# Normalised rows of six layer norms: which engine writes them

**Profile.** The page is one execution under the profiler, slowest core; times in us unless marked ns, Lnnn a source line. Parts: engine busy times, 40 slices in busy tenths (PEclk is TensorE's granted clock), DMA queues, the critical chain, the costliest instruction groups (busy, mean ns, idle before and its releaser), DMA issues. The chain is left out here.

```text
span 767.8 us, 15932 instructions; the slowest of 8 cores (754.3 to 767.8 us)
## 1 busy us (share of the span) xinstructions
PE 604.7 (79%) x6260; PEld 403.8 (53%) x6260; DVE 486.8 (63%) x1105; ACT 378.2 (49%) x1116; POOL 167.2 (22%) x231
## 2 busy tenths in 40 slices
PE   0878899976867889899999897875877878776855
PEld 0655666655444455565565574453454554445543
DVE  0635677765785786476566566774894587497432
ACT  0243777763422343673663763343656635564522
POOL 0102121101014404205215100331331242242000
PEclk9978999996987998999999998997998987899997
DMA  8900000000000000000000000020020002002000
GB/s 187 325 11 1 2 2 2 3 1 1 1 1 0 1 1 1 2 3 1 1 2 1 2 2 1 1 49 1 1 49 2 2 0 49 1 3 49 15 1 14
DMA packets 6072, 15.20 MB, mean 20 GB/s; under 512 B 941, under 2 KB 3373, under 8 KB 5486
## 3 DMA queue, kind: packets, MB, share of 16 engines
q1 hardware_dynamic: 5998, 14.18, 6.8%
HBM read 9.99 MB, written 0.52 MB: 14 GB/s over the span
## 5 line engine op out<-in xcount | busy, mean ns | idle before, releaser
L838 ACT ACTIVATE s_probs<-ps,s_nm 128x128 f32<-128x128 f32 (+3 forms) x384 | 179.8, 479 | 77.5 <-DVE s_nm L1123 66.4
L1123 DVE TENSOR_REDUCE s_nm<-ps 128x1 f32<-128x384 f32 (+3 forms) x256 | 112.8, 482 | 45.4 <-PE ps L490 45.3
L486 PE MATMUL ps<-s_k,s_q 64*128 64x384 f32 (+3 forms) x512 | 102.9, 492 | 2.8 <-ACT s_q L898 1.5
L572 PE MATMUL ps<-s_turn,s_v 128*32 128x128 f32 (+1 forms) x1280 | 94.4, 287 | 12.4 <-DVE s_turn L1140 9.5
L1140 DVE COPY s_turn<-ps 128x512 f32<-128x512 f32 (+1 forms) x112 | 68.5, 611 | 55.3 <-PE ps L527 53.5
L527 PE MATMUL ps<-ident,s_probs 64*128 64x64 f32 x1536 | 73.8, 233 | 30.2 <-ACT s_probs L838 29.9
L527 PEld LDWEIGHTS ps<-ident,s_probs 64*128 64x128 f32 x1536 | 59.3, 142 | 63.1 <-issue 59.9
L858 ACT COPY s_turn<-ps 128x512 f32<-128x512 f32 (+1 forms) x112 | 58.8, 525 | 52.0 <-PE ps L527 51.2
L572 PEld LDWEIGHTS ps<-s_turn,s_v 128*32 128x32 f32 (+1 forms) x1280 | 69.2, 127 | 24.8 <-ACT s_turn L858 11.1
L838 ACT ACTIVATION_READ_ACCUMULATOR s_probs<-ps,s_nm 128x1 f32 x384 | 79.7, 208 | 0.0
L1006 POOL TENSOR_TENSOR s_o<-s_turn 128x256 f32<-128x256 f32 x64 | 48.8, 785 | 83.8 <-DVE s_turn L1180 83.6
(11 more groups left out here) (165 smaller groups left out, 977.9 us busy)
## 6 DMA issues: line engine op xcount, KB each, us to landing
s_o<-s_v SPq DMA_DIRECT2D x4, 512.0 KB, 4.4
w1qkv<-in_w1qkv_dram SPq DMA_DIRECT2D x1, 1536.0 KB, 10.3
wqkv<-in_wqkv_dram SPq DMA_DIRECT2D x1, 1536.0 KB, 14.6
s_o<-s_v SPq DMA_DIRECT2D x4, 384.0 KB, 5.7
s_o<-in_wmod_dram SPq DMA_DIRECT2D x2, 384.0 KB, 5.7
gw<-in_gw_dram SPq DMA_DIRECT2D x1, 682.0 KB, 17.3
s_k<-in_masks_dram SPq DMA_DIRECT2D x1, 544.0 KB, 7.2
s_x<-in_x_dram SPq DMA_DIRECT2D x2, 256.0 KB, 8.8
```

What stands on the lines that cost most here:

```text
L486: pe.matmul(st.bank(e)[:, at:at + n], st.q[half, to_q, qt * P:(qt + 1) * P], st.k[half, tile, 0:n], start=True, stop=False)
L572: ins = pe.matmul(st.bank(2)[rows:rows + A.out, qt * P:(qt + 1) * P], v, part, start=(kt == 0), stop=(kt == qt))
L838: ins = act.activation(st.probs[:, 2 * (k % 2) + e, at:at + width], st.bank(e)[:, at:at + width], ACT.Exp, bias=st.nm[:, col:col + 1], acc ...
L1123: ins = dve.tensor_reduce(st.nm[:, col:col + 1], st.bank(e)[:, at:at + n], AX.X, ALU.max, negate=True)
```

**Starting point.**

| what | before |
|---|---|
| time, median of 3 runs | 766.44 us (766.26 to 768.59) |
| the profiled execution: its own time / span of the slowest core | 769.6 us / 767.8 us |
| PE (matmul) busy | 604.7 us, 79% of the span |
| DVE busy | 486.8 us, 63%, 1105 instructions |
| ACT busy | 378.2 us, 49% |
| POOL busy | 167.2 us, 22%, 231 instructions |
| POOL L966 waiting for the statistics of DVE | 77.8 us in 11 waits |
| DVE L1075 waiting for the roots of POOL | 7.6 us in 10 waits |
| PE L467 waiting for DVE L1075 | 7.2 us in 4 waits |

**Computes.**

```python
def _layernorm(x, axis=-1, eps=1e-05):
    m = jnp.mean(x, axis=axis, keepdims=True)
    v = jnp.var(x, axis=axis, keepdims=True)
    return (x - m) / jnp.sqrt(v + eps)

def shift_token(t):                      # the second half of the features comes from the token before
    t1, t2 = jnp.split(t, 2, axis=-1)
    t2 = jnp.pad(t2, ((0, 0), (1, 0), (0, 0)))[:, :-1]
    return jnp.concatenate([t1, t2], axis=-1)

h = _layernorm(x) * (1 + ca) + sa        # norm 0
x = x + ga * differential_attention(h)
h = _layernorm(x) * (1 + cb) + sb        # norm 1
x = x + gb * gated_ffn(h)
h = _layernorm(x) * (1 + ca) + sa        # norm 2 (second modulation)
x = x + ga * rotary_attention(h)
h = _layernorm(x) * (1 + cb) + sb        # norm 3
for l in range(2):                       # a transformer inside: local attention, then a feed-forward
    h = h + local_attention(shift_token(h) @ wqkv[l]) @ wo[l]
    g = _layernorm(shift_token(h)) * ln_g[l] + ln_b[l]      # norms 4 and 5
    a, b = jnp.split(g @ w1[l] + b1[l], 2, axis=-1)
    h = h + (a * gelu(b)) @ w2[l] + b2[l]
x = x + gb * h
```

**Change tried.** For all six norms POOL, right behind the power, writes the normalised rows that have an SBUF source: the 4 whole tiles of 128 features in norms 0 to 3, the 4 halves of 64 features in norms 4 and 5. DVE writes only the 4 halves that come from PSUM in norms 4 and 5. All count on the same semaphore xhat, so what waits for tmp waits as before. In norm 3 POOL waits for x_ready as DVE does ahead of the statistics.

```diff
@@ pool_rstd
             pool.tensor_tensor(st.rstd[:, :], st.var[:, :], mhalf[:, :].to_broadcast([P, NT]), ALU.pow).then_inc(st.rstd_step.sem, 1)
+            pool.wait_ge(st.rstd_step.sem, st.rstd_step.at(2, n))
+            if n == 3:
+                pool.wait_ge(st.x_ready.sem, st.x_ready.at(1, 3))
+            src, part = (st.y, slice(0, 64)) if n >= 4 else (st.x, slice(0, D))
+            for t in range(NT):
+                pool.tensor_scalar(st.tmp[:, t, part], src[:, t, part], st.mv[:, t, 0:1], st.rstd[:, t:t + 1], ALU.subtract, ALU.mult).then_inc(st.xhat.sem, 1)
@@ dve_xhat
         def dve_xhat(dve, st, n, src, moved=None):
+            if moved is None:
+                return
             dve.wait_ge(st.rstd_step.sem, st.rstd_step.at(2, n))
             halves = ((slice(0, D), src),) if moved is None else ((slice(0, 64), src[:, :, 0:64]), (slice(64, D), moved))
             for t in range(NT):
-                for part, w in halves:
+                for part, w in halves[1:]:
                     dve.tensor_scalar(st.tmp[:, t, part], w[:, t, :], st.mv[:, t, 0:1], st.rstd[:, t:t + 1], ALU.subtract, ALU.mult).then_inc(st.xhat.sem, 1)
```

**Forecast.** It took the late stages to be bound by a chain from PE to DVE, ACT and back. Shifted norms 3 us plus DVE's queue 1 to 4 us gave 4 to 7 us off, less collisions: 762 us, range 757.5 to 767.

**After the run.** New time over old: 1.0215, so slower.

| | before | after |
|---|---|---|
| time, median | 766.39 us (766.26 to 768.59, 4 runs) | 783.08 us (781.48 to 785.59, 4 runs) |
| ratio | | 1.0215, 95% interval 1.0193 to 1.0238: slower, by about 2% |
| profiled execution, own time / span of its slowest core | 769.6 / 767.8 us | 782.5 / 780.6 us |
| span, median of the 8 cores | 757.8 us | 776.4 us |
| PE busy, median of the 8 cores | 595.6 us | 605.5 us |

The kernel became 16.7 us slower. The page before is that of core 3, the page after that of core 7, each the slowest of its execution.

A forecast was written before the change was run, and what follows sets the result against it.

The forecast's parts named there:

- the price of a piece on POOL: POOL's writing of normalised rows: a one-input operation near 300 ns for 128 elements, near 230 ns for 64.
- The path of the norm itself stays as it is: Whole-tile norms: POOL's four pieces take about 1.2 us, about as much as DVE's four at 343 ns each.
- POOL's rotations for the other stream start later: POOL's list: rotations for the other stream start about 1.2 us later where they stand behind a norm.
- Each shifted norm gets about 1 us shorter: Shifted norms: POOL's four halves end with DVE's four after about 1 us; three norms on the chain, 3 us.
- What is gained there is DVE's queue: Whole-tile norms: DVE loses 32 pieces (11 us) and 7.6 us idle; PE takes most back, leaving 1 to 4 us.
- The strongest way to the other side: POOL needs 600 ns or more per piece: whole-tile norms 1.2 us longer, shifted 0.4 us, rotations late; near 769 us.

**Why the prediction was wrong.**

The main cause of the measured outcome: POOL needs 792 ns for one whole tile of 128 x 128 (subtract and multiply with two scalars per row) where DVE needs 343 ns, and the four of a norm stand between the root and what reads the rows: 3.12 us in place of 1.11 us, in each of the eight whole-tile norms (four norms, two streams). When pieces of the same cost were added to the kernel before, with nothing but the wait for them put on the path and DVE still writing all rows, it took 781.33 us against 766.17 us, nearly the change's 783.08 us against 766.39 us. With the same POOL work and no wait for it the cores at a mean granted clock of 0.92 or more took 763.4 us against 761.0 us. POOL's occupation is worth 2.4 us by that, and 6.7 us by single profiled executions; the wait is worth the rest, most of the loss.

- The step that failed is the price of a piece on POOL: "A one-input operation of 128 elements should then lie near 300 ns, one of 64 near 230 ns". Measured 792 and 579 ns. I had bounded the price from a POOL copy of 512 elements (611 ns) and a two-input operation of 4 elements (287 ns), neither of which does two arithmetic steps with a scalar per row over many elements. From 64 to 128 elements the operation grows by 213 ns, 3.3 ns for each, where POOL's two-input additions before grew from 785 ns at 256 elements to 1264 ns at 512, 1.9 ns for each, and the copy needs 1.2 ns for each even with its fixed part counted in. "One input" was taken for cheap, and the two arithmetic steps and the scalars were left out; which of these makes the piece dear was not tested.
- "The path of the norm itself stays as it is" in the whole-tile norms fell with it. Eight norms times 2.0 us are 16 us on the paths. In six of the eight the first reader of the rows came about 2 us later; in the other two it comes about 5 us behind the root in any case, and nothing changed. PE's idle time at its transposes grew by 6.8 us, and DVE got 7.9 us of new waits in norm 3; each such wait stops an in-order list that serves both streams.
- That POOL's rotations for the other stream start later, which the prediction named, is so, but by the four dearer pieces and not by 1.2 us: at norm 1 of the second stream PE's wait for a rotated tile of the first went from 1.9 to 5.1 us, and to 5.2 us also where nobody waited for the pieces. It is the visible part of what POOL's occupation costs.
- "Each shifted norm gets about 1 us shorter": only one of the four got shorter, by 0.7 us. From the start of the root to the transposes norm 5 went from 3.1 to 3.4 us in both streams, norm 4 stayed at 3.5 us in the first stream and went from 5.9 to 5.2 us in the second. DVE's four halves take 1.10 us as forecast, POOL's four 2.25 us, against 2.01 us for all eight on DVE. The end of a norm goes by the slower of the two. With the shifted norms left to DVE and the whole-tile ones on POOL the kernel took 780.53 us, 1.9% above before against 2.15% for the full change, so beside the rest of the change they give back nothing measurable.
- "What is gained there is DVE's queue", 1 to 4 us: DVE's busy time fell by 14.3 us and its wait for the roots by 3.7 us, and nothing of it is seen in the time. The kernel with only the wait on POOL, in which DVE keeps all that work, is no slower (781.3 us) than the change (783.1 us). In norm 3 DVE lost 7.9 us to the new wait in its own list.
- The strongest way to the other side was the right one, POOL at 600 ns or more for a piece, and its price was wrong: 769 us. By its own words 1.2 us in eight norms are already about 10 us. I had counted them as if PE would absorb most, as it does with savings. The longer waits on PE's list were not absorbed, and they cost twice: PE's busy time rose from 595.6 to 605.5 us for the same 6260 matmuls while the mean granted clock fell from 0.935 to 0.921. About 10 of the 19 us by which the median core became longer are busy time. That most of it follows from the waits is shown by kernels that differ only in the wait: the same POOL work left the clock at 0.931 without the wait, as in the kernel before on that chip, and with the wait it fell to 0.916 from 0.93. In busy time that pair has 600.1 and 605.9 us, 5.8 us more with the wait; a further 4.5 us stand between the kernel before and the one with POOL's work alone (595.6 and 600.1 us) and are not explained. These are medians over the cores of one execution each, and the executions did not share a chip throughout.
- That POOL writes at all, or hands over to PE, is not the cause: with one tile of four on POOL and three on DVE the cores at a clock of 0.92 or more took 761.6 us against 761.0 us.

The Trainium skill, "GPSIMD Engine Reference", section 4.1 "Engine selection", calls VectorE the engine for elementwise work on a tile and POOL about two times slower with two inputs, "1-input is roughly line-rate". The trace bears out the choice, and not that last remark for this operation: one input, 792 ns against DVE's 343 ns, 2.3 times as long.

What stays open: how the loss divides between the norms. With norm 3 alone on POOL the kernel lost 1.7 us, so most lies in norms 0 to 2, or in their sum with norm 3; they were not run one by one. What the shifted norms do alone is open too: only 5 cores of that kernel had a clock of 0.92 or more, with a median of 756.8 us against 761.0 us. It is known only beside the rest of the change, within the width of the two overlapping ratios.

**What to carry to other kernels.**

Price an operation on the engine that is to take it by a row of the same operation at two sizes; a copy or an addition on that engine is no bound for a two-step operation, and where no such row exists the range must reach to the two-input price per element and beyond (here 1.9 ns against the 3.3 ns measured). Work moved off a busy engine helps only if it is off the path afterwards: here POOL had 78% of its time free, and its four pieces were still what PE's transposes and, in norm 3, DVE waited for. Look too at what the new engine does next: POOL's rotations behind the pieces came late for PE. If such work is to be shared, give the slow engine as many pieces as it ends in the time of the other's: one of four was free in this kernel, four of four cost 2%.

**What the runs showed of the hardware.**

- POOL's subtract-and-multiply with two scalars per row takes 579 ns for 64 elements and 792 ns for 128: 3.3 ns for an element and about 366 ns fixed, if it is a line. In the change it is steady, 791 to 797 ns in 32 pieces. Where DVE writes tiles by the same operation in the same moment it is slower: 828 ns on average with the unused pieces beside DVE's four tiles, 866 ns with one tile of four on POOL.
- Added waits of about 2 us in PE's and DVE's lists show up again behind them in TensorE's granted clock: in the 10 us that begin 10 us behind the root of norm 3 it is 0.67 to 0.75 on all eight cores with the wait for POOL's pieces, and 0.85 to 1.00 with the same pieces and no wait.
